# A fused RWKV and mixture-of-experts kernel: the last chunks' projections and scores reordered, and products of ones put into TensorE's waits

**Profiler page.** The page is one execution under the profiler, slowest core; times in us unless marked ns, Lnnn a source line. Parts: engine busy times, 40 slices in busy tenths (PEclk is TensorE's granted clock), DMA queues, the critical chain, the costliest instruction groups (busy, mean ns, idle before and its releaser), DMA issues.

```text
span 731.5 us, 14706 instructions
## 1 busy us (share of the span) xinstructions
PE 636.5 (87%) x4472; PEld 595.0 (81%) x4472; DVE 457.7 (63%) x963; ACT 392.8 (54%) x715; POOL 304.9 (42%) x353
## 2 busy tenths in 40 slices
PE   5999999999957599999999999999999999997000
PEld 4887878878746499999999999999999999996000
DVE  3769999999994575574554654455444444432694
ACT  3566586577651263645545464655636364542474
POOL 5111044644655557282371641551921722122363
PEclk9999999999975599999999999999999999999555
DMA  8400232322226436905142141141141112101893
GB/s 254 137 29 1 87 101 82 107 91 83 88 87 231 144 101 223 330 28 175 44 136 70 44 160 52 42 161 46 49 154 38 39 46 59 32 27 32 276 304 117
DMA packets 57116, 78.75 MB, mean 108 GB/s; under 512 B 5190, under 2 KB 46611, under 8 KB 56884
## 3 DMA queue, kind: packets, MB, share of 16 engines
q1 hardware_dynamic: 41540, 51.59, 21.8%
q0 software_dynamic: 6496, 16.99, 6.5%
q10 hardware_dynamic: 8976, 8.72, 4.3%
HBM read 49.14 MB, written 28.92 MB: 107 GB/s over the span
## 4 chain that ended last, share of the span: by engine, by line
PE 67%; DVE 16%; issue 7%; ACT 3%; POOL 2%; DMA 2%; SPq 0%; ACTq 0%; DVEq 0%; POOLq 0%
PE hT_ps L869 27%; PE y_ps L878 26%; PE vr_ps L722 4%; PE k_ps L722 4%; PE xT_ps L887 2%; PE wo_ps L730 2%; DVE o_all L1214 2%; PE small_ps L744 1%; DVE stats L1312 1%; DVE newton L1237 1%; DVE newton L1235 1%; DVE newton L1242 1%; POOL rstd_c L689 1%; DVE num L1304 1%; DVE num L1307 1%
## 5 line engine op out<-in xcount | busy, mean ns | idle before, releaser
L869 PE MATMUL hT_ps<-xTh,wx 128*128 128x256 f32 x1120 | 211.3, 287 | 0.7 <-issue 0.6
L878 PE MATMUL y_ps<-wx,aTh 128*128 128x256 f32 x1088 | 197.5, 283 | 0.9 <-DVE y_sb L1200 0.9
L869 PEld LDWEIGHTS hT_ps<-xTh,wx 128*128 128x128 f32 x1120 | 178.2, 193 | 1.0 <-issue 0.9
L878 PEld LDWEIGHTS y_ps<-wx,aTh 128*128 128x128 f32 x1088 | 169.7, 192 | 1.1 <-issue 1.1
L1192 DVE TENSOR_TENSOR aTl<-hT_ps,aTh 128x512 fp32r<-128x512 f32 x140 | 93.1, 688 | 119.2 <-ACT aTh L1080 119.2
L670 POOL DMA_INDIRECT expert_out_dram<-y_sb,dest x70 | 68.3, 976 | 238.0 <-DVE y_sb L1200 222.3
L869 PE MATMUL hT_ps<-xTl,wx 128*128 128x256 f32 x560 | 159.2, 284 | 0.0
L878 PE MATMUL y_ps<-wx,aTl 128*128 128x256 f32 x544 | 154.0, 283 | 0.0
L1074 ACT ACT_TABLE_LOAD x33 | 42.3, 1283 | 170.4 <-PE hT_ps L869 165.2
L1074 ACT ACTIVATE hT_ps<-hT_ps,b_c 128x256 f32<-128x256 f32 x280 | 113.8, 469 | 18.2 <-DVE dest L1182 14.8
L869 PEld LDWEIGHTS hT_ps<-xTl,wx 128*128 128x128 f32 x560 | 108.3, 193 | 0.0
(11 more groups left out here) (194 smaller groups left out, 855.2 us busy)
## 6 DMA issues: line engine op xcount, KB each, us to landing
staging<-in_L_ffn_W SPq DMA_DIRECT2D x16, 1024.0 KB, 8.5
recs<-records_dram ACTq DMA_DIRECT2D x33, 258.0 KB, 2.7
yy<-expert_out_dram SPq DMA_DIRECT2D x16, 512.0 KB, 5.5
xin<-in_L_attn_x SPq DMA_DIRECT2D x16, 256.0 KB, 4.3
xres<-in_L_attn_x SPq DMA_DIRECT2D x16, 256.0 KB, 3.0
x_dram<-rec SPq DMA_DIRECT2D x16, 256.0 KB, 3.4
xx<-x_dram SPq DMA_DIRECT2D x2, 2048.0 KB, 20.2
out<-res SPq DMA_DIRECT2D x16, 256.0 KB, 3.7
```

Of the source, the lines that this page charges most:

```text
L869: ins = pe.matmul(hT_ps[b][:, f, :], wx[:, s, part, off:off + P], xpart[t.slot % 2][:, cc, :], start=k == 0, stop=k == len(terms) - 1)
L878: ins = pe.matmul(y_ps[h], apart[t.slot % 2][:, fc, h * P:(h + 1) * P], wx[:, s, part, off:off + C], start=k == 0, stop=k == len(terms) - 1)
```

**Old kernel.**

| | us |
|---|---|
| median of 3 runs (lowest to highest) | 736.69 (736.32 to 737.68) |
| the profiled execution's own time | 733.24 |
| its span in the profile | 731.5 |
| PE busy | 636.5 (87%) |
| DVE busy | 457.7 (63%) |
| ACT busy | 392.8 (54%) |
| POOL busy | 304.9 (42%) |

**Task.**

```python
def reference(x, time_decay, time_first, mix_k, mix_v, mix_r, Wk, Wv, Wr, Wo, W1, b1, W2, b2, Wg, bg):
    # x is (2, 2048, 256); 8 experts, hidden width 1024, the best 2 for each token
    xx = shift_by_one_token(x)
    k, v, r = [(x * m + xx * (1 - m)) @ W.T for m, W in ((mix_k, Wk), (mix_v, Wv), (mix_r, Wr))]
    x = layernorm(x + (sigmoid(r) * wkv(time_decay, time_first, k, v)) @ Wo.T)   # wkv: a scan over the tokens
    logits = x @ Wg + bg
    scores, idx = top_k(logits, 2)
    comb = scatter(softmax(scores), idx)
    h = einsum('td,edf->etf', x, W1) + b1
    a = where(expert_is_even, gelu(h), silu(h))
    y = einsum('etf,efd->etd', a, W2) + b2
    return layernorm(x + einsum('te,etd->td', comb, y))
```

**Change tried.** The second projection of the last two chunks goes to the first bank of `k_ps`. In step 7 both projections of chunk 6 stand in front of the transposes of chunk 5, and in step 8 both of chunk 7 in front of the scores of chunk 6. On VectorE, in step 8, residual and statistics of chunk 7 stand in front of the choices of chunk 6. In the opening and from step 7 to step 9 TensorE gets products of a bf16 matrix of ones, 512 columns each, whose results nobody reads.

```diff
--- before.py
+++ after.py
@@ -406,6 +406,10 @@
                 eng.wait_ge(rec_out[n], users(n) * REC_DMAS)
                 eng.wait_ge(x1_out[n], users(n) * B * 16)
 
+        def wo_bank(c, b):
+
+            return k_ps[:, 0, :].rearrange("p (h d) -> p h d", h=TH) if b == 1 and c.number >= NCH - 2 else wo_ps[:]
+
         def wscaled_of(n):
 
             return wscaled[n][:].rearrange("p c b t -> p (c b t)").rearrange("p (a c d) -> p a c d", a=2, c=CC)
@@ -695,6 +699,14 @@
         @block.tensor
         def _(pe):
             pe.wait_ge(made2, 9)
+
+            def idle_products(n, out_ps):
+
+                for _ in range(n):
+                    pe.matmul(out_ps.rearrange("p (a b) -> p a b", a=4), ones_h[:], ones_h[:].unsqueeze(1).broadcast_to([P, 4, P]),
+                              start=True, stop=True)
+
+            idle_products(6, vr_ps[0][:])
             pe.wait_ge(consts_in, 5 * 16)
             pe.transpose(small_ps[:, 256:256 + 5 * CC], const_rows[:], ident[0:5 * CC, 0:5 * CC]).then_inc(consts_turned, 1)
 
@@ -727,7 +739,7 @@
             def out_project(c, b):
                 for h in range(TH):
                     for cc in range(CC):
-                        ins = pe.matmul(wo_ps[:, h, :], mixed[:, cc, b, h * P:(h + 1) * P], wo[:, cc, :],
+                        ins = pe.matmul(wo_bank(c, b)[:, h, :], mixed[:, cc, b, h * P:(h + 1) * P], wo[:, cc, :],
                                         start=cc == 0, stop=cc == CC - 1)
                 ins.then_inc(wo_done, 1)
 
@@ -778,6 +790,8 @@
                     if c.number == 0:
                         pe.wait_ge(gate_in, 48)
                     after(pe, res_done, (c - 1).upto(2))
+                elif c.number >= NCH - 2:
+                    pe.wait_ge(nd_done, Step(None, NCH - 1, 2, NCH).upto(CC))
                 else:
                     pe.wait_ge(res_done, c.upto(2, 1))
                 pe.wait_ge(mixed_done, c.upto(B, n + 1))
@@ -817,7 +831,9 @@
             def step(i):
                 if i.number == -2:
                     transpose_x(i + 2)
+                    idle_products(4, vr_ps[0][:])
                     turn_biases()
+                    idle_products(5, vr_ps[0][:])
                 elif i.number == -1:
                     project_k(i + 1)
                     transpose_x(i + 2)
@@ -827,11 +843,20 @@
                     ahead, behind, routed = i + 1, i - 1, i - 2
                     if ahead.exists:
                         project_k(ahead)
-                    if i.number == NCH:
+                    if i.number == NCH - 1:
+                        project_out(behind, 0)
+                        project_out(behind, 1)
                         transpose_x1(routed)
+                        score_rows(routed)
+                        idle_products(18, k_ps[:, 1, :])
+                    elif i.number == NCH:
+                        idle_products(4, k_ps[:, 1, :])
+                        transpose_x1(routed)
+                        idle_products(4, k_ps[:, 1, :])
                         project_out(behind, 0)
+                        project_out(behind, 1)
                         score_rows(routed)
-                        project_out(behind, 1)
+                        idle_products(4, k_ps[:, 1, :])
                     else:
                         if behind.exists:
                             project_out(behind, 0)
@@ -841,11 +866,14 @@
                             transpose_x1(routed)
                         if i.number > NCH:
                             turn_early(1)
+                            idle_products(2, k_ps[:, 1, :])
                         if ahead.exists:
                             project_r(ahead)
                         if behind.exists:
                             project_out(behind, 1)
                         score_rows(routed)
+                        if i.number > NCH:
+                            idle_products(6, k_ps[:, 1, :])
                     if (i + 2).exists:
                         transpose_x(i + 2)
                     if ahead.exists:
@@ -1347,7 +1375,7 @@
                 dve.wait_ge(wo_done, c.upto(2, b + 1))
                 if b == 0:
                     dve.wait_ge(xres_in[c.slot], c.turn(16 * B, 16 * B))
-                dve.tensor_tensor(xres[c.slot][:, b], wo_ps[:], xres[c.slot][:, b], ALU.add).then_inc(res_done, 1)
+                dve.tensor_tensor(xres[c.slot][:, b], wo_bank(c, b), xres[c.slot][:, b], ALU.add).then_inc(res_done, 1)
 
             def step(i):
                 if i.number < 0:
@@ -1365,7 +1393,7 @@
                     if i.number == NCH - 1:
                         stages += [(place, i - 2)]
                 elif i.number == NCH:
-                    stages = [(divide, i - 1), (residual_0, i - 1), (choose, i - 2), (residual_1, i - 1), (statistics, i - 1),
+                    stages = [(divide, i - 1), (residual_0, i - 1), (residual_1, i - 1), (statistics, i - 1), (choose, i - 2),
                               (place, i - 2)]
                 else:
                     for n in range(EARLY):
```

**Forecast.** It took a serial chain through several engines as the bound where the change acts, with no engine full, and TensorE behind it. Gains of 4.0 + 1.9 + 2.5 = 8.4 us gave 728.3 us, range 724.5 to 732.5.

**Outcome.** The kernel needs nearly the same time, 0.37% less.

The kernel after takes 734.84 us (median of 20 runs, 732.76 to 738.51), the kernel before 737.75 us (median of 20, 736.32 to 739.72) in the same comparison. The ratio is 0.9963, 95% interval 0.9953 to 0.9973: faster by 0.37%, or 2.9 us. Forecast were 8.4 us.

The account below looks back on a forecast made before the run.

Parts of the forecast that it names:

- what follows is bound by TensorE: After the drain: TensorE sets the time there, so the whole summed gain of 8.4 us should reach the end.
- The opening's products: Opening: products of ones raise TensorE's level for the 24 key matmuls, up to 2.7 us, counted as 2.5.
- The second projection in the keys' bank: Drain, last chunk: a score block of 4.1 us leaves the path, the root begins earlier; at most 5.2 us, taken 4.0.
- the bound: Drain: GpSimd issues scatters until 234.64, so the root's earlier start gives at most 5.2 us.
- The price itself: Drain: the score block between the last chunk's two projections, which share one PSUM bank, 4.1 us with its bias rows.
- Half of the level's gain in the drain: Drain: higher TensorE level saves up to 2.2 us on the first expert product, 1.6 on last scores; half of 3.8 counted.

**Why the prediction was wrong.**

The prediction forecast 728.3 us, 8.4 us faster than the three runs it knew; measured were 2.9 us (ratio 0.9963, 0.9953 to 0.9973). The direction was right. The size was wrong because two of its assumptions were: that a faster TensorE in the drain shortens the way to the next block, and that whatever is gained there arrives at the end, as what follows is bound by TensorE.

**The main cause.** While GpSimd issues record scatters (it writes a chunk's records to their places in DRAM), signals of TensorE reach their waiters late, and the way from the drain, where the last two chunks pass through their stages with nothing new coming in, to the expert products in blocks of 256 records runs through such a stretch. In means of three traces of each kernel, the first expert product began 5.7 us earlier after the change (248.4 for 254.1 us), but ScalarE activated the last of its four PSUM banks only 3.1 us earlier (262.1 for 265.2). The rest hangs on that bank: in nine of ten traces the fetch of the next records followed its activation by 10.0 to 10.3 us, as VectorE works off the bank and then the table of blocks. So the third block's first product came 3.1 us earlier too (282.6 for 285.7).

Ten traces were taken of six kernels, and nine show the lateness, two of the three traces of the unchanged kernel among them; in the tenth, the one that the prediction was read from, every TensorE signal arrived at once. With the last chunk's scatters held back until the first block was activated, the fourth bank was activated 7.8 us after the first expert product began, against 12.8 us in the changed kernel as it is. Held back, the scatters then delayed the fetch of the next records by their own landing, and the time stayed the same, ratio 0.9966 to the kernel before. So the scatters stand in the way on either side: beside the product they delay its signals, behind it they delay the fetch.

The end of the scatters alone does not set the time. The change moved it from 265.2 to 259.6 us (means of three traces each), but it lay at 259.1 us with the opening's products alone and at 260.8 with the new order alone (one trace each), and those brought 1.7 us and no difference that can be measured. In these two traces, and in one of the three of the changed kernel, the last chunk's scatters followed those of the chunk before after a pause of 1.1 to 1.3 us; in the five other traces with late signals, the held-back run aside, the pause was 3.2 to 3.8. With the short pause TensorE itself was held up, 3.8 to 6.9 us for the twelve matmuls of the fourth bank instead of 1.4, and the bank was activated 3.9 to 4.3 us behind the last scatter instead of 1.4 to 1.6. What the pause does was not tested by itself.

**The opening's products (forecast 2.5 us): right in kind, the size open.** The 24 key matmuls took 5.90 us instead of 8.35. TensorE ran at its higher level from the first of them, by the matmuls themselves: before the change they come 0.43 us apart until 16.1 us and 0.24 behind that, after it 0.24 throughout (the profile's clock row shows 1.00 in both). Further traces of the kernel before have 7.94 and 7.16 us for them, so the trace that was read was the slowest of three. Alone, these products gave a ratio of 0.9977 (0.9960 to 0.9995), 1.7 us, and the interval holds 2.5. The Trainium skill, page "TensorE: Matmul & The Clock Gate", section "What's actually happening", calls the throttled state the default, which activity releases; the traces agree, 0.348 us for a key matmul after an idle opening and 0.246 behind products of ones.

**The second projection in the keys' bank (forecast 4.0 us, at most 5.2): right at the place where it acts.** The projections took 2.13 and 1.89 us back to back, and the root of the last chunk's normalisation began on GpSimd at 232.29 instead of 239.84, at once behind GpSimd's scatter, where the bound had been put. Against the earlier start of the whole, about 2.3 us at that point, the root came another 5.2 us sooner. The price itself was one execution's: the score block that the second projection had to wait for took 4.1 us there, but 2.3 in the two other traces of the kernel before, at the higher level. In these VectorE waited 0.8 and 1.9 us for the second projection's late signal instead, until 1.3 and 1.2 us after the last scatter. (The block that took 1.95 us at the higher level is two chunks before the last, not one, as the prediction has it.) Some of the gain was spent at once: the choices of the chunk before stand behind the statistics now, and its scatters start 4.6 us after the root (232.29 to 236.89), where before they started 2.9 us after it (239.84 to 242.72). Without any products of ones, the new order alone brought no difference that can be measured, ratio 0.9995 (0.9977 to 1.0014).

**Half of the level's gain in the drain (forecast 1.9 us): it did not reach the next block.** TensorE was at its lower level again when the first expert product began, 0.50 granted from 249 to 254 us, so that this product took 8.3 us for its 48 matmuls. The last scores stayed at 3.58 us in one trace and took 1.95 in the two others. Products of ones in a wait of several microseconds did not keep the level to the end of it. Nor could a faster product have helped much, as its activations waited for the scatters. Yet these products are not worthless: the drain with them and without the opening's gave 0.9967 (0.9952 to 0.9982), 734.83 us against 736.23 with the order alone in the same comparison. By which way they help stays open: the bank came 1.5 us behind the last scatter with them and 4.1 without, but 4.3 in one trace of the kernel that has them all.

**"What follows is bound by TensorE, so it should all move": wrong twice.** The expert blocks, from the third one's first product to the last product, did take the same 389.7 to 390.3 us in all six traces of the two kernels. But at their beginning the scatters intervene, as told, and behind them the last phase, from the last expert product to the end, became longer: 60.6 us (means) in three traces against 58.6, in every trace longer. That takes back 1.9 us. In the means of the traces 1.4 us are left at the end of the span (733.0 for 734.3), where the timed runs have 2.9; three traces of each kernel, whose times lie up to 6 us apart, do not settle that difference, and without the unchanged kernel's first trace the third block's 3.1 us would be 4.6. Why the unchanged last phase takes longer stays open. Its last scatter takes longer to land (2.87 to 3.27 us for 2.32 to 2.38), and the phase was 59.5 to 59.6 us with the opening's or the drain's products alone, 58.5 with the order alone and 61.6 with the scatters held back, so it seems to go with the products, or with the program's length or place in memory. This was not tried.

**What one trace could not tell.** The prediction took its rows from an execution of 733.24 us, below each of the 20 runs of the kernel before that it was compared with, and subtracted what it found there from the median of its three runs. The rows were true, but the execution was a lucky one: in it the fourth bank was activated at 262.65 us, in the two later traces at 267.75 and 265.15.

**What to carry to other kernels.**

Before a chain is shortened, look which other engine's work ends beside it: here the next block needed both TensorE's product and GpSimd's scatters, and an earlier start of the one or an earlier end of the other did not move it by as much. A profiled execution that is faster than all the timed ones is not the kernel to subtract from; either of two further traces of the unchanged kernel shows the late signals. Dummy products pay where they stand directly in front of matmuls that everything waits for, as in the opening, and should be tried alone, since the gains of two places need not add up.

**What the runs showed of the hardware.**

While GpSimd issued its scatters (eight of them, one each 1.28 us), a signal of TensorE's matmuls came to its waiter up to 9.6 us after the bank's last matmul (written by 250.6, activated at 260.24), in batches; in eight of nine traces the waiters went on 1.1 to 1.7 us after the last scatter, in the ninth, with the scatters held back, still during them. Outside such stretches ScalarE follows TensorE by 0.02 us (262.63 to 262.65 in the first trace of the kernel before). The Trainium skill, page "TensorE: Matmul & The Clock Gate", section "The cost: per-tile semaphore tail", has increments of packed matmuls serialise at some 26 ns each; the quiet stretches are no worse than that, and the longest delay here is over three hundred times as long. What holds the signals up is not shown. One trace of ten has the same scatters and no late signal. It also holds more semaphore records than the nine others, 848 for 356 to 420 between 215 and 275 us; so it is not excluded that the recording of the profile has a part in the lateness.
